# Sparse attention scores in fp32 row halves instead of split fp32r, an earlier start of the expert routing, and another order of reloading X

**Trace summary.** How to read it: one execution, slowest core, us unless ns; L and a number is a source line. 1 busy time by engine, 2 the same in 40 slices (tenths; PEclk the granted TensorE clock), 3 DMA queues, 4 the chain that set the end, 5 groups by cost and what they waited for, 6 DMA issues and landing times.

```text
span 859.3 us, 18504 instructions
## 1 busy us (share of the span) xinstructions
PE 781.3 (91%) x6083; PEld 657.0 (76%) x6084; DVE 506.8 (59%) x1191; ACT 378.5 (44%) x788; POOL 345.8 (40%) x405
## 2 busy tenths in 40 slices
PE   5899967899999999999998788857789999999997
PEld 4476735889999999999887566644568888888886
DVE  3697873533333333333333899963567777777774
ACT  1365632043333333333320565544237666576663
POOL 2243430545555555555532988831222121221210
PEclk9999988999999999999999999987899999999999
DMA  6990029012222222222226466600440000100100
GB/s 188 380 342 1 2 68 330 20 32 33 35 35 35 35 36 36 37 37 37 37 26 160 98 152 178 108 1 6 99 105 14 20 23 15 26 20 18 24 13 19
DMA packets 78654, 61.88 MB, mean 72 GB/s; under 512 B 46432, under 2 KB 72624, under 8 KB 78480
## 3 DMA queue, kind: packets, MB, share of 16 engines
q1 hardware_dynamic: 65936, 44.69, 17.7%
q0 software_dynamic: 12576, 16.55, 11.0%
q10 hardware_dynamic: 96, 0.04, 0.0%
HBM read 43.40 MB, written 11.57 MB: 64 GB/s over the span
## 4 chain that ended last, share of the span: by engine, by line
PE 68%; DVE 11%; issue 9%; POOL 5%; DMA 4%; ACT 2%; DVEq 1%; SPq 0%; ACTq 0%; POOLq 0%
PE psS L1475 15%; PE psB L1491 14%; PE psP L1280 8%; PE psB L1616 7%; PE psS L1584 7%; DVE experts L936 2%; DMA hn<-d_h,row_i 2%; PE psA L1521 2%; PE psA L1629 2%; PE psS L1533 2%; PE psP L1546 2%; PE psA L1280 1%; PE psS L1354 1%; PE psA L1336 1%; PE psA L1366 1%
## 5 line engine op out<-in xcount | busy, mean ns | idle before, releaser
L1475 PE MATMUL psS<-hT,kblk 128*128 128x128 f32 x1248 | 145.9, 275 | 1.3 <-issue 0.9
L1475 PEld LDWEIGHTS psS<-hT,kblk 128*128 128x128 f32 x1248 | 142.5, 192 | 1.8 <-issue 1.1
L1491 PE MATMUL psB<-experts,hid 128*128 x624 | 141.2, 379 | 0.8 <-DVE y_sb L1101 0.8
L1491 PEld LDWEIGHTS psB<-experts,hid 128*128 128x128 f32 x624 | 115.6, 190 | 15.3 <-issue 1.2
L538 POOL DMA_INDIRECT d_x<-y_sb,carry x39 | 63.1, 1618 | 120.1 <-DVE y_sb L1105 120.1
L312 ACT COPY kblk<-experts 128x1024 f32 x39 | 40.8, 1046 | 125.6 <-PE psS L1475 121.1
L312 DVE COPY kblk<-experts 128x1024 f32 x39 | 27.2, 696 | 109.6 <-PE psS L1475 108.7
L783 ACT ACTIVATE b_all<-psS,experts 128x1024 f32<-128x1024 f32 x64 | 77.4, 1209 | 12.0 <-DVE experts L1221 11.5
L1219 DVE TENSOR_REDUCE experts<-psS 128x1 f32<-128x1024 f32 x64 | 77.6, 1213 | 3.8 <-PE psS L1584 2.2
L1280 PE MATMUL psP<-ident,b_all 128*128 128x128 f32 x512 | 67.8, 276 | 4.8 <-ACT b_all L783 3.9
L1584 PE MATMUL psS<-keys_r,q_r 128*128 128x512 f32 x256 | 69.7, 415 | 0.0
(11 more groups left out here) (227 smaller groups left out, 1413.3 us busy)
## 6 DMA issues: line engine op xcount, KB each, us to landing
experts<-L_ffn_w SPq DMA_DIRECT2D x16, 1024.0 KB, 12.4
experts<-fside_Bx16xSxS SPq DMA_DIRECT2D x16, 512.0 KB, 4.3
keys_r<-keys_r POOLq DMA_DIRECT2D x16, 256.0 KB, 4.4
d_h<-hid SPq DMA_DIRECT2D x8, 256.0 KB, 3.3
d_x<-X SPq DMA_DIRECT2D x8, 256.0 KB, 3.5
q_r<-q_lo_r POOLq DMA_DIRECT2D x32, 64.0 KB, 1.9
out<-X SPq DMA_DIRECT2D x16, 128.0 KB, 1.7
X<-x SPq DMA_DIRECT2D x1, 1536.0 KB, 10.2
```

The source lines that it names most:

```text
L1475: last = pe.matmul(psS[:, r % 2, f * P:(f + 1) * P], w1_now[:, c, f * P:(f + 1) * P], hT[:, r % 2, c, :], start=c == 0, stop=c == KC - 1)
L1491: last = pe.matmul(psB[:, 0:D], hid_T[:, r % 2, f, :], experts[:, bass.ds(e, 1), o:o + D].rearrange("p o n -> p (o n)"), start=f == 0, sto ...
```

**Old kernel.**

| | us |
|---|---|
| median of 3 runs | 859.44 (858.41 to 864.35) |
| profiled execution: its own time | 861.0 |
| profiled execution: span | 859.3 |
| TensorE busy (PE) | 781.3 (91%) |
| VectorE busy (DVE) | 506.8 (59%) |
| ScalarE busy (ACT) | 378.5 (44%) |
| GpSimd busy (POOL) | 345.8 (40%) |

**Task.**

```python
x = x + L0_xattn(layernorm(x), ctx)            # 16 heads of 16, 64 keys, relative bias
x = x + L0_ffn(layernorm(x))                   # top 2 of 8 experts, 256 -> 1024 -> 256
x = x + L1_xattn(layernorm(x), ctx, ctx, side) # bias from a side input [2, 16, 1024, 64]
x = x + L1_ffn(layernorm(x))
def L1_ffn(x):
    dist = softmax(mean(x @ Wr + br, axis=1))  # one row of 16 heads for each batch
    top_vals, top_idx = top_k(dist, 4)
    g = take(softmax(scatter(top_vals)), top_idx)
    Q, K, V = (take(heads(x @ W + b), top_idx) * g for each of q, k, v)   # heads of 64
    out = softmax(Q @ K.T / sqrt(64)) @ V      # 1024 keys for each query
    return concat_heads(out) @ Wo + bo
```

**Patch.**

- Sparse attention: queries and keys are kept once in fp32, two heads on the two halves of the partitions (64 rows each). The scores of a pair of heads are eight matmul instructions of 64 rows, which fill both halves of psS. The low parts, their subtraction on VectorE and the moves across partitions are gone. Whole transposed heads are copied by one engine (the even head by VectorE, the odd one by ScalarE), and the order of work in a tile is changed. Keys, values and queries ahead of the loop are interleaved in another order.
- Routing: the first three groups are normed and two of them transposed within the end of the first cross attention; the gate's matmuls take the tokens as the stationary side, so that logits come out with tokens on partitions; the two best experts are found for each half of the tiles; the product with the token numbers moves from GpSimd to ScalarE; the offsets' one-hot table is made in two parts.
- X for the second cross attention is loaded as one tile, then three, and the other twelve behind the first two side tiles.

```diff
-        keys_hi, keys_lo = [[[keys_r[:, b, part_of, k, :] for k in range(RK)] for b in range(B)] for part_of in range(2)]
-        q_e, q_lo = q_r[:, :, :, :, :], q_lo_r[:, :, :, :]
-        probs_e = b2_flat.rearrange("p (a n) -> p a n", a=2)
-        probsT_e = kblk_flat[0].rearrange("p (a c n) -> p a c n", a=2, c=TB)
+        keys_e = cut(B, RK // 2, S)
+        q_e = cut(2, RK // 2, P)
+        probs_e = cut(2, S)
+        probsT_e = cut(2, TB, P)
...
-            sp.dma_start(X[:, 0:X_FIRST, :], x1_v[:, 0:X_FIRST, :]).then_inc(G["x1_in"], 16)
-            sp.dma_start(X[:, X_FIRST:NT, :], x1_v[:, X_FIRST:NT, :]).then_inc(G["x1_rest_in"], 16)
+            sp.dma_start(X[:, 0:1, :], x1_v[:, 0:1, :]).then_inc(G["x1_in"], 16)
+            sp.dma_start(X[:, 1:X_FIRST, :], x1_v[:, 1:X_FIRST, :]).then_inc(G["x1_next_in"], 16)
...
+            sp.dma_start(X[:, X_FIRST:NT, :], x1_v[:, X_FIRST:NT, :]).then_inc(G["x1_rest_in"], 16)
             steps(sp, [(2, TB)], side_in)
...
-            pool.wait_ge(G["r_one_hot_set"], 1)
-            for k in range(TOPK):
-                last = pool.tensor_tensor(in_block[:, k * NT:(k + 1) * NT, :], in_block[:, k * NT:(k + 1) * NT, :],
-                                          token16[:, :].unsqueeze(2).to_broadcast([P, NT, NBLK]), ALU.mult)
-            last.then_inc(G["r_in_block_set"], 1)
...
-            def across(dst, src, done):
-
-                for u in range(2):
-                    pool.dma_start(dst(u)[(1 - u) * RD:(2 - u) * RD], src(u)[u * RD:(u + 1) * RD]).then_inc(done, 16)
-
-            def q_across(t, r):
-
-                pool.wait_ge(G["e_qlo"], t + 1)
-                pool.tensor_tensor(pool_scratch[:, 1:2], minus_half[:, :], minus_half[:, :], ALU.add).then_inc(G["e_qlo_seen"], 1)
-                pool.wait_ge(G["e_qlo_seen"], t + 1)
-                carry_wait()
-                across(lambda u: q_e[:, r % 2, u], lambda u: q_lo[:, r % 2], QA[r % 2])
-
-            def keys_across(b):
-                for pr in range(RK // 2):
-                    pool.wait_ge(G["e_klo"], (b * RK // 2 + pr + 1) * S // 512)
-                    for keys in (keys_hi, keys_lo):
-                        across(lambda u: keys[b][2 * pr + u], lambda u: keys[b][2 * pr + u], G[f"e_keys_across{b}"])
             select_vq(0)
-            keys_across(0)
             select_vq(1)
-            q_across(0, 0)
-            keys_across(1)
-            q_across(1, 1)
...
-            def r_logitT(g, r):
-                act.wait_ge(G["r_logitT_ps"], g + 1)
-                act.copy(logitT[:, r % 2, :], (psA, psB)[r % 2][0:E, 0:2 * P]).then_inc(G["r_logitT"], 1)
-
-            def r_body(g, r):
-                if r + 1 < NG:
-                    r_hT(g + 1, r + 1)
-                r_logitT(g, r)
             r_hT(0, 0)
-            steps(act, [0, (1, NG - 1), NG - 1], r_body)
+            steps(act, [(1, NG - 1), NG - 1], r_hT)
...
+            for t in range(NT):
+                slabs = in_block[:, :, :].rearrange("p (k t) n -> p k t n", k=TOPK)[:, :, t, :]
+                last = act.mul(slabs, slabs, token[:, t:t + 1])
+            last.then_inc(G["r_in_block_set"], 1)
...
-            def q_copy(t, r):
-                act.wait_ge(G["e_q_ps"], t + 1)
-                for k in range(RK):
-                    p0 = k % 2 * RD
-                    last = act.activation(q_e[p0:p0 + RD, r % 2, k % 2, k // 2, :], psA[p0:p0 + RD, k // 2 * P:(k // 2 + 1) * P], ACT.Identity,
-                                          bias=b_sel[r // TB][p0:p0 + RD, 0, k // 2:k // 2 + 1])
-                last.then_inc(G["e_qhi"], 1)
+            def q_copy(t, r, j):
+                act.wait_ge(G["e_q_ps"], 2 * t + j + 1)
+                act.activation(q_e[:, r % 2, j, :], psA[:, j * P:(j + 1) * P], ACT.Identity, bias=b_sel[r // TB][:, 0, j:j + 1])\
+                   .then_inc(G["e_q"], 1)
...
+            def keys(b, i):
+                act.wait_ge(G["e_kT_ps"], b * KU + i + 1)
+                act.activation(keys_e[:, b, i // 2, i % 2 * 512:(i % 2 + 1) * 512], psS[:, i // 2, i % 2 * 512:(i % 2 + 1) * 512],
+                               ACT.Identity, bias=b_sel[b][:, 1, i // 2:i // 2 + 1]).then_inc(G["e_k"], 1)
...
-            def pT_copy(t, r, k):
-                act.wait_ge(G["e_pT_ps"], t * RK + k + 1)
-                if k < 2 and r >= 1:
-                    act.wait_ge(G["e_oT_ps"], 2 * t)
-                elif k >= 2:
-                    act.wait_ge(G["e_oT_ps"], 2 * t + 1)
-                act.copy(probsT_e[:, k % 2, 0:TB // 2, :], psP[:, 0:512].rearrange("p (c n) -> p c n", c=TB // 2))\
-                   .then_inc(G["e_pT_act"], 1)
+            def pT_copy(t, r, j):
+
+                act.wait_ge(G["e_pT_ps"], t * RK + 2 * j + 2)
+                if r or j:
+                    act.wait_ge(G["e_oT_ps"], 2 * t + j)
+                act.copy(probsT_e[:, 1], psP[:, :].rearrange("p (c n) -> p c n", c=TB)).then_inc(G["e_pT_act"], 1)
...
+                    if r >= NT - 2:
+                        dve.wait_ge(A["rstd"], 3 * l + 1)
+                        for g in range(r - NT + 2, 2 * (r - NT + 2) + 1):
+                            group_normed(l, g, g)
                     dve.wait_ge(s["o_ps"], base + t + 1)
                     dve.wait_ge(s["scaleT"], base + t + 1)
                     dve.tensor_tensor(oT, psB[:, 0:D].rearrange("p (c n) -> p c n", c=KC), row_scaleT, ALU.mult).then_inc(s["oT"], 1)
-                    if l == 0 and r + 4 >= NT:
-                        i = (r - EARLY) * EARLY // 4
-                        tile_stats(l, i, i + EARLY // 4)
-                    if l == 1 and r in (NT - 6, NT - 5):
+                    if r in (NT - 6, NT - 5):
                         i = (r - (NT - 6)) * TB // 2
                         tile_stats(l, i, i + TB // 2)
-                    if l == 1 and r == NT - 4:
+                    if r == NT - 4:
                         tile_moments(l, 0, TB)
-                    if l == 1 and r >= NT - 2:
-                        dve.wait_ge(A["rstd"], 3)
-                        for g in range(2 * (r - NT + 2), 2 * (r - NT + 2) + 2):
-                            group_normed(l, g, g)
+                    if l == 0 and r in (NT - 4, NT - 3):
+                        tile_stats(l, 2 * r - TB * 2, 2 * r - TB * 2 + 2)
+                    if r == NT - 1:
+                        group_normed(l, 3, 3)
+                    if l == 0 and r == NT - 2:
+                        tile_stats(l, NT - 4, NT - 2)
+                        tile_moments(l, TB, NT - 2)
+                    if l == 0 and r == NT - 1:
+                        tile_stats(l, NT - 2, NT - 1)
 
                 def x_add(t, r):
                     dve.wait_ge(s["y_ps"], base + t + 1)
...
                     keys_values(1)
                 scores(0, 0)
                 scores(1, 1)
-                if l == 0:
-                    steps(dve, [0, 1, (2, NT - 4), NT - 4, NT - 3, NT - 2, NT - 1], body)
-                    tile_moments(l, 0, EARLY)
-                else:
-                    steps(dve, [0, 1, (2, NT - 6)] + list(range(NT - 6, NT)), body)
+                steps(dve, [0, 1, (2, NT - 6)] + list(range(NT - 6, NT)), body)
...
+            def two_best(half):
+
+                ts = slice(half * TB, (half + 1) * TB)
+                number = iota[:, 0:E].unsqueeze(2).to_broadcast([P, E, TB])
+                dve.wait_ge(G["r_logit_ps"], (half + 1) * NG // 2)
+                link(dve.tensor_copy(logit[:, :, ts], (psP, psB)[half][:, 0:TB * E].rearrange("p (t e) -> p e t", e=E)))
+                left = logit
+                for k in range(TOPK):
+                    over_experts(small[:, k, ts], left[:, :, ts], ALU.max)
+                    link(dve.tensor_tensor(ra[:, :, ts], left[:, :, ts], wide(small[:, k, ts]), ALU.is_equal))
+                    link(dve.scalar_tensor_tensor(ra[:, :, ts], ra[:, :, ts], -float(E), number, ALU.mult, ALU.add))
+                    over_experts(small[:, 4, ts], ra[:, :, ts], ALU.min)
+                    link(dve.tensor_tensor(hot[:, k, :, ts], ra[:, :, ts], wide(small[:, 4, ts]), ALU.is_equal))
+                    if k == 0:
+                        link(dve.scalar_tensor_tensor(rc[:, :, ts], hot[:, 0, :, ts], -3e38, logit[:, :, ts], ALU.mult, ALU.add))
+                        left = rc
+                dve.tensor_tensor(hot16[:, :, ts], hot[:, 0, :, ts], hot[:, 1, :, ts], ALU.add).then_inc(G["r_hot16"], 1)
             dve.wait_ge(G["tables_set"], 1)
-            left = logit
-            for k in range(TOPK):
-                over_experts(small[:, k, :], left[:, :, :], ALU.max)
-                link(dve.tensor_tensor(ra[:, :, :], left[:, :, :], wide(small[:, k, :]), ALU.is_equal))
-                link(dve.scalar_tensor_tensor(ra[:, :, :], ra[:, :, :], -float(E), number, ALU.mult, ALU.add))
-                over_experts(small[:, 4, :], ra[:, :, :], ALU.min)
-                link(dve.tensor_tensor(hot[:, k], ra[:, :, :], wide(small[:, 4, :]), ALU.is_equal))
```

(304 more changed lines are left out.)

140 lines of the change are left out of this document (55 added, 85 removed).

**After the run.** The kernel now needs 1.5% less time.

The changed kernel takes 846.19 us (845.63 to 847.32) against 860.1 us (858.41 to 864.35) before: a ratio of 0.9845, interval 0.9823 to 0.9867. It is faster, by 14 us.

What follows compares the result with a forecast made beforehand. TensorE was taken to bound the sparse attention, running without a pause at 13.43 us per tile. Sum: 859 - 3 - 10 - 8 - 3 = 835 us, 837 with the first cross attention's longer tail; range 820 to 857 us.

Steps and rivals of the forecast that it cites:

- the loop of 16 tiles at -3 us: Sparse attention's loop: score groups save 0.6 us per tile, most lost again to waits; -3 us for 16 tiles.
- wait for the copy: Sparse attention's loop: the second head's whole transpose waits for one ScalarE copy, taking back part of 0.6 us per tile.
- wait for the exponentials: Sparse attention's loop: a pair of heads fills both score buffers, so the next pair waits for both exponentials.
- The rival that was named: Sparse attention's loop: lost score buffering stalls every half tile by 1 us, 32 us in all, about 870 us; slower 0.1.
- The preparation ahead of the loop, -10 us: First keys to first transposes: low parts, moves and waits go, second batch's values run behind first scores; -10 us of 46.
- Routing, -8 us: Routing: no transposed logits, early groups inside the cross attention, halved selection and ScalarE's token product included; -8 us.
- the longer tail of the first cross attention: End of the first cross attention: its longer tail moves the forecast from 835 to 837 us.
- Reload, -3 us: Second cross attention: first scores had waited until 470.73 us for the side input behind all of X; -3 us.

**Why the prediction was right, and where its sum was off.**

**Main cause.** The 14 us come from the routing and the reload of X (by stages 13.3 and 2.5 us less, with 3.5 us more ahead of them; no run took the two apart). The rewrite of the sparse attention, the larger part of the diff, is worth nothing that could be measured: with the old sparse attention and only the new routing and reload the kernel took 844.30 us, beside 844.87 us for the whole change on the same chip, and on another chip 841.83 us at a ratio of 0.9816 to the kernel before, where the whole change has 0.9845 (0.9823 to 0.9867). Inside the rewrite two large effects cancel: 17.4 us won ahead of the loop, 15.8 us lost in it; in the two profiles from one chip it is 15 us won and 16 lost.

**The step that failed: the loop of 16 tiles at -3 us.** The forecast saved 0.6 us per tile on the scores, and let two waits, one for the exponentials and one for ScalarE's copy of a whole head, take most of that back. The loop got 15.8 us longer (220.04 to 235.87 us), a tile 14.50 instead of 13.43 us. From start to start these 1.07 us are 0.73 us of wait for the copy, which was named and made too small, and 0.43 us of longer transposes (the four of a tile take 3.84 instead of 3.41 us), which were not named; all else sums to 0.09 us less, the scores' saving included. The wait for the exponentials did not come.

- The wait for the copy is alone larger than the 0.6 us that it was to be paid from: TensorE stands ahead of the second pair's product, since ScalarE now copies a whole head (1.01 us) where before two engines copied half of it each (0.59 and 0.68 us), and only 0.61 us of other work lies in between. With that copy made in two pieces, and the product begun on the first, the wait fell to 0.30 us, the loop by 7.3 us and the kernel to 838.37 us (0.9776 of the kernel before on that chip). So mended, the rewrite does pay: from the second cross attention's last sum to the end it took 279.9 us, and the old sparse attention on the same chip 288.1 us.
- It took the fp32 score group on row halves as 1.8 us against 2.10 us before. But 2.10 us was the length that the timeline shows for a group, its tail included, in which the next group already runs; from start to start the two groups of a tile took 1.94 us (681.74 to 683.68) and 2.06 us before, and 1.92 us each after. So 0.16 us per tile was saved. The forecast also read the cost of the row halves too low: it took eight 64-row instructions of the cross attention, at 1.13 us, for about half of 8 x 0.22 = 1.76 us, and they are 0.64 of it. And the transposes next to the 64-row groups grew. With the scores made by matmuls over all 128 rows (half of the keys left out, to keep TensorE's work alike) a group took 1.72 us, the four transposes of a tile 0.30 us less, and the loop 9.1 us less.

Transposes, score group and the start of the next transposes in TensorE's timeline, before and after:

```profile
687.44 1.09 PE L1280 MATMUL psP<-ident,b_all 128*128 128x128 f32 x8
688.29 2.18 PE L1584 MATMUL psS<-keys_r,q_r 128*128 128x512 f32 x8
690.35 1.06 PE L1280 MATMUL psP<-ident,b_all 128*128 128x128 f32 x8
```
```profile
688.82 1.09 PE L1205 MATMUL psP<-ident,experts 128*128 128x128 f32 x8
689.84 1.99 PE L1513 MATMUL psS<-experts 64*128 64x512 f32 x8
691.76 1.09 PE L1205 MATMUL psP<-ident,experts 128*128 128x128 f32 x8
```

The 9.1 us are not all a loss against the kernel before, whose score groups took 1.94 and 2.06 us and not 1.72. The two edits were not run together.

**The rival that was named, and did not come.** The slow case of the prediction was a stall for the lost score buffering, 1 us in every half tile. The second exponential of the pair ends at 696.36 us (696.15 + 0.21), the score group that needs its buffer starts at 697.17 us, and when TensorE was made faster in either of the two ways, the tile followed.

**The preparation ahead of the loop, -10 us.** Right: from the first keys to the first transposes 37.1 us instead of 46.2. Not foreseen were another 8.3 us won between the end of the second cross attention and the first keys. There the last group of tokens is now normed before VectorE waits for the chosen heads, and 16 instead of 28 matmul instructions keep TensorE busy ahead of the keys (2.26 instead of 5.35 us). VectorE's timeline before and after:

```profile
586.18 0.73 DVE L910 TENSOR_SCALAR hid<-X,moments,inv_std 128x256 f32<-128x256 f32 x2
```
```profile
567.66 1.36 DVE L847 TENSOR_SCALAR hid<-X,moments,inv_std 128x256 f32<-128x256 f32 x4
```

Before, that norm stood 15.6 us behind the last sum of the cross attention (570.59 us), behind the copies of the chosen weights; after, it and the group ahead of it start 9.6 us behind that sum (558.07 us). That most of these 8.3 us belong to the rewrite is shown on one chip: with the old sparse attention this stage took 21.3 us, with the whole change 14.2 us. What each of the two steps is worth rests on the traces alone.

**Routing, -8 us.** Right in kind, and larger by stage: from the first cross attention's last sum to the first expert block 33.5 us instead of 46.8. The stages ahead took 3.5 us more in that execution, so 9.8 us reached the blocks. In the six profiles with the new routing this stage took 31.8 to 37.3 us. The forecast had put the longer tail of the first cross attention at 2 us; in five other profiles with the same code the last sum came at 118.4 to 121.9 us, against 120.47 us before, so there is no sign of a longer tail.

**Reload, -3 us.** Right: from the reload's issue to the first scores 9.1 us instead of 11.6.

So 14 us came instead of the 22 forecast, because the loop term was 19 us off. That the time still came so near is in part luck: the unforeseen 8.3 us ahead of the keys and the larger routing gain, neither of which has to do with the loop, came in against it.

**What to carry to other kernels.**

Read an instruction group's cost from start to start, not from its shown length, before pricing what replaces it. Where a loop has TensorE without a pause, a rewrite that gives one engine a whole copy instead of two engines half of it must be checked against the work that lies between the copy's input and its reader: 1.01 us behind 0.61 us of cover is a stall in every turn, however idle the engines are on average. When a change has several parts, run each alone on one chip: here the large part, as it stood, was worth nothing, and its own preparation and loop had to be timed apart to see why.

**What the runs showed of the hardware.**

**Behind 64-row groups the next weights are not loaded ahead.** In the changed kernel a group of scores is two heads on 64 of the 128 rows each. After such a group the transposes' weight load starts with the first transpose, at 684.58 us, with 0.76 us of an idle loader ahead of it. Before, behind a full-height group, it started 0.23 us ahead of its matmul. With the scores at full height in the changed kernel, and the same waits in the program, it starts 0.18 us ahead. Timelines of PEld and PE, after and then before, and PEld with the scores at full height, where the matmul starts at 676.55 us:

```profile
684.58 0.86 PEld L1205 LDWEIGHTS psP<-ident,experts 128*128 128x128 f32 x8 [0.76 <-issue]
684.59 1.09 PE L1205 MATMUL psP<-ident,experts 128*128 128x128 f32 x8
```
```profile
683.45 1.02 PEld L1280 LDWEIGHTS psP<-ident,b_all 128*128 128x128 f32 x8
683.68 1.04 PE L1280 MATMUL psP<-ident,b_all 128*128 128x128 f32 x8
```
```profile
676.37 0.98 PEld L1205 LDWEIGHTS psP<-ident,experts 128*128 128x128 f32 x8 [0.49 <-issue]
```

The two row halves do overlap: eight 64-row instructions of 512 columns take 1.92 us, where four at full height take 1.72 us and eight one after the other would take an estimated 3.44 us (8 x 0.43), so the overlap is not free; whether the 0.20 us come from the height or from the larger number of instructions was not told apart. The Trainium skill, TensorEngine Tiling (Array Packing), section Tiling Modes, says that changing the tiling mode drains TensorE; by that rule each score group has such a change at both ends. The trace agrees: the transposes' weights are not loaded ahead, and with full-height scores the transposes of a tile are 0.30 us shorter. Nor are they behind the products with the values, whose matmuls use 64 columns: there the transposes' weight load and first matmul start at 688.81 and 688.82 us in the changed kernel and at 687.43 and 687.44 us before.

**The first stages vary with the granted clock from execution to execution.** With the same code for them, the first expert block started at 150.2, 153.6, 153.7, 155.4, 156.2 and 157.5 us in six profiles. In the stretch from 120 to 135 us the granted clock was 1.00 in the first of these and 0.58 in the one with 156.2 us, a mixture of the two levels 2.4 and 1.2 GHz, although TensorE was busy for 14.65 and 15.00 of the 15 us, and for 25.89 of the 30 us ahead, at 1.00, in both; the gate's eight instructions for one group took 0.96 us at the one level and 1.72 at the other. What lowered the clock there no run shows. The spread is half of the change's gain, and a reason to compare kernels by stages and on one chip.
